# Products into a free PSUM bank around the first image's normalization and squeezes, on one core

## What was changed

`keep_busy(n)` makes 2n float32 products of 128 x 392 (one for each half of the partitions of the result) into the odd PSUM banks, which nothing reads before the first real product there starts them anew. TensorE makes 4 pairs ahead of the first `group_means`, 1 behind it, 3 behind `group_spread` and 15 behind the last squeeze of the first image, all in program order with its other work. Two waits for loads of image 0 stand ahead of the first of them.

```diff
@@ -394,12 +394,25 @@
+            def keep_busy(count):
+
+                for n in range(count):
+                    for h in range(HALVES):
+                        pe.matmul(odd_banks[h * S:(h + 1) * S, 0, 0:QC], wsq_raw[:, 0, :], images[0][:, 0, h, 0:QC],
+                                  start=True, stop=True)
+
             pe.wait_ge(consts_landed, 5 * 16)
+            pe.wait_ge(landed[0][0][0], 16)
+            pe.wait_ge(landed[0][BANDS - 1][KC - 1], 16)
+            keep_busy(4)
             group_means(0)
+            keep_busy(1)
             group_spread(0)
+            keep_busy(3)
             bias_shift(0)
             for n in range(QUARTERS):
                 squeeze(0, 0, n)
+            keep_busy(15)
             pe.wait_ge(weights_ready, 1 + PLANES)
             images_run(pe, period)
```

## The program it belongs to

```python
def _L0_conv_ref(x, squeeze_w, squeeze_b, expand1x1_w, expand1x1_b, expand3x3_w, expand3x3_b):
    s = jax.nn.relu(jnp.einsum('oc,nchw->nohw', squeeze_w, x) + squeeze_b[None, :, None, None])   # 512 -> 64
    e1 = jax.nn.relu(jnp.einsum('oc,nchw->nohw', expand1x1_w, s) + expand1x1_b[None, :, None, None])  # 64 -> 256
    e3 = jax.lax.conv_general_dilated(s, expand3x3_w, window_strides=(1, 1), padding=((1, 1), (1, 1)),
                                      dimension_numbers=('NCHW', 'OIHW', 'NCHW'))                 # 64 -> 256
    e3 = jax.nn.relu(e3 + expand3x3_b[None, :, None, None])
    return jnp.concatenate([e1, e3], axis=1)

x = x + _L0_conv_ref(_gn(x), ...)     # _gn: (g - mean) / sqrt(var + 1e-5) in 32 groups of 16 channels
```

## Baseline

| | |
|---|---|
| time, median of 3 runs | 1540.14 us (1539.99 to 1544.46) |
| the profiled execution: its time, its span | 1542.65 us, 1540.8 us |
| TensorE busy, whole span | 1490.6 us (97%) |
| VectorE, GpSimd, ScalarE busy | 1236.4, 1134.4, 816.9 us |
| mean granted TensorE clock | 0.994 |
| TensorE in the first 100 us: idle for | 23.2 us (until the statistics), 0.7, 2.0, 1.2, 5.3, 2.4, 0.9 us |
| first `group_means` starts at | 23.15 us |
| last constants (`sq_bias_raw`): issued at, to landing | 12.10 us, 9.5 us |
| last `w_low` of VectorE ends at; VectorE's next work | 37.0 us; planes at 42.32 us |

### Its profile

One profiled execution on the slowest core, in us unless ns is written; L12 is line 12 of the kernel. 1 busy time (PEld: TensorE's weight loads), 2 busy tenths in 40 slices (PEclk: granted clock), 3 DMA queues, 4 the chain that ended last, 5 costly groups with the idle time before them and its releaser, 6 DMA issues.

```text
span 1540.8 us, 38179 instructions
## 1 busy us (share of the span) xinstructions
PE 1490.6 (97%) x14592; PEld 1247.9 (81%) x14592; DVE 1236.4 (80%) x2277; ACT 816.9 (53%) x1062; POOL 1134.4 (74%) x589
## 2 busy tenths in 40 slices
PE   2799999999999999999999999999999999999997
PEld 1688889888889888889888889888889887888886
DVE  7787887887888888887887888888888887878852
ACT  1455555555555555555555555555555554555554
POOL 3477787777787777787777887777887776877777
PEclk9899999999999999999999999999999999999999
DMA  9377877778877777877788877778877788777734
GB/s 311 125 280 286 309 271 258 268 278 293 305 266 267 265 281 293 302 266 265 267 283 294 295 257 275 269 288 294 290 263 268 269 293 294 276 251 262 277 141 178
DMA packets 140614, 415.07 MB, mean 269 GB/s; under 512 B 8592, under 2 KB 8976, under 8 KB 140432
## 3 DMA queue, kind: packets, MB, share of 16 engines
q1 hardware_dynamic: 70800, 207.05, 40.1%
q10 hardware_dynamic: 69632, 205.54, 34.8%
HBM read 207.03 MB, written 205.52 MB: 268 GB/s over the span
## 4 chain that ended last, share of the span: by engine, by line
PE 91%; POOL 2%; DVE 2%; DMA 2%; issue 1%; SPq 1%; ACT 1%; POOLq 0%; ACTq 0%; DVEq 0%
PE odd L298 26%; PE squeeze L264 21%; PE even L298 19%; PE shared L298 13%; PE shared L319 6%; PE even L319 2%; PE odd L319 1%; PE squeeze L282 1%; POOL stage L567 1%; DMA image<-expand_w_dram 1%; DVE pieces L618 1%; POOL image L559 1%; DMA image<-x_dram 1%; PE squeeze L272 1%; PE squeeze L276 1%
## 5 line engine op out<-in xcount | busy, mean ns | idle before, releaser
L567 POOL TENSOR_TENSOR stage<-stage,image 128x784 f32<-128x784 f32 x256 | 515.6, 2014 | 287.9 <-ACT stage L461 287.9
L618 DVE BATCH_NORM_STATS2 pieces<-image 128x6 f32<-128x392 f32 x1024 | 497.0, 552 | 26.6 <-DMA image<-x_dram 26.0
L559 POOL TENSOR_TENSOR image<-e_kept,image 128x784 f32<-128x784 f32 x256 | 501.6, 1974 | 7.2 <-ACT e_kept L453 7.2
L461 ACT ACTIVATE stage<-stage,e_bias 128x784 f32<-128x784 f32 x256 | 243.2, 951 | 218.2 <-DVE stage L713 142.0
L264 PE MATMUL squeeze<-image,wsq 128*64 128x392 f32 x2048 | 345.3, 495 | 1.2 <-ACT rows L426 1.2
L264 PEld LDWEIGHTS squeeze<-image,wsq 128*64 128x64 f32 x2048 | 144.8, 138 | 180.8 <-issue 178.9
L298 PE MATMUL odd<-p_high,w_high 64*128 64x398 f32 x1536 | 269.9, 346 | 0.0
L298 PE MATMUL odd<-p_low,w_high 64*128 64x398 f32 x1536 | 266.3, 341 | 0.0
L298 PE MATMUL odd<-p_high,w_low 64*128 64x398 f32 x1536 | 265.9, 341 | 0.0
L453 ACT ACTIVATE e_kept<-shared,e_bias 128x784 f32<-128x784 f32 x160 | 146.6, 916 | 193.6 <-PE shared L319 166.5
L683 DVE TENSOR_TENSOR p_low<-planes,p_high 128x784 fp32r<-128x784 f32 x128 | 155.1, 1212 | 59.7 <-ACT p_high L433 58.3
(11 more groups left out here) (76 smaller groups left out, 2118.5 us busy)
## 6 DMA issues: line engine op xcount, KB each, us to landing
image<-x_dram SPq DMA_DIRECT2D x256, 784.0 KB, 7.5
out_dram<-image ACTq DMA_DIRECT2D x128, 784.0 KB, 5.7
out_dram<-stage ACTq DMA_DIRECT2D x128, 784.0 KB, 4.8
image<-expand_w_dram SPq DMA_DIRECT2D x2, 576.0 KB, 11.6
wsq_raw<-squeeze_w_dram SPq DMA_DIRECT2D x1, 128.0 KB, 12.8
image<-expand_w_dram SPq DMA_DIRECT2D x2, 64.0 KB, 12.1
averager<-group_mean_dram SPq DMA_DIRECT2D x1, 64.0 KB, 9.8
sq_bias_raw<-squeeze_b_dram SPq DMA_DIRECT2D x2, 0.2 KB, 9.5
```

The costliest lines, as they stand in the source:

```text
L461: act.activation(rows_of, rows_of, ACT.Relu, bias=e_bias[:, chunk:chunk + 1]).then_inc(e3_relu, 1)
L559: pool.tensor_tensor(res, e1_kept[j % 2][:, :, :], res, ALU.add).then_inc(e1_out, 1)
L567: pool.tensor_tensor(rows_of, rows_of, x_rows, ALU.add).then_inc(e3_out, 1)
L618: dve.bn_stats(pieces[:, k, 2 * q + h, :], images[b][:, k, h, q * QC:(q + 1) * QC]).then_inc(pieces_done, 1)
```

## Forecast, written ahead of the run

TensorE was taken to run without a stop after the first 70 us, keeping any gain; -2.6 us at the plane near 62.6 us and +0.7 at the front gave -1.9, about 1538.2 us, range 1535.6 to 1541.3.

## Timing with the edit

The edit cost 1.2% of the run time.

The kernel with the change takes 1560.1 us (median of 6 runs, 1556.93 to 1562.03) beside 1541.82 us of the kernel before (6 runs): a ratio of 1.0115, 95% interval 1.0099 to 1.0131. The profiled executions have spans of 1560.2 and 1540.8 us.

The account below looks back on a forecast made before the run.

Parts of the forecast that it names:

- The two stretches at half clock at the start: TensorE from 46.9 to about 51.5 and 62.65 to about 68.5 us, behind idle gaps: a pair every 0.33 us, not 0.18.
- the 15 pairs: Behind the first image's squeezes: 9.9 us, 41.7 to 51.6; first plane 4.6 us late at full clock, first stretch gains nothing.
- the 4 pairs ahead of the group means: At the front: 4 to 5 us of products, means some 3.5 us late, VectorE's chain moved by 0.3 to 1.2 us.
- The sum of these: Whole start: 2.6 us won at the plane held until 62.6 us, 0.7 lost at the front, net -1.9 us.
- Behind that TensorE runs without a stop: After the first 70 us TensorE never stops, so a gain or loss made by then stays to the end.
- The strongest way to a slower kernel: The remaining gap near 62 us still drops the clock while the front is 3 us late: 1543 us.

## Looking back

### Why the prediction missed: the start was right, the rest of the program was taken as fixed

**The cause of the 1.15%.** The change puts 184 instructions into TensorE's program ahead of a loop that branches back three times. TensorE's code comes in transfers of 16,384 bytes, about one for every 250 instructions. In the new place of the loop, the transfer that the taken branch has to wait for starts 1.0 to 1.5 us behind the branch's start, not 1.5 to 2.0 us ahead of it. So the branch takes 3.3 to 4.1 us instead of 0.4 to 1.0. That it waits for this transfer is inferred: in seven kernels all 21 taken branches ended 2.35 to 2.60 us behind its start. Some 24 instructions behind the loop's head TensorE waits again; that a transfer's end stands there is inferred from the place and time of that wait. In these gaps, the first or the second, TensorE's clock falls to half. The three stretches from image to image that hold a branch are 18.6 us longer together, while the start gained 2.3 us. The products' work has no part in it: with all of them cut to 1 column, and the instructions kept in number, the kernel took 1560.5 us beside 1542.9 of before. With the change whole and 72 instructions more, so that the loop stands 256 later, it took 1540.3 us beside 1542.9 (ratio 0.9984, 0.9974 to 0.9993). An earlier schedule is ruled out by the same run, which is as early and has no such gap.

The Trainium skill's page "Runtime: NRT & Kernel Launch", section "Instruction fetch mechanics", says that code is refilled in blocks of 16 KiB (256 instructions), and that a taken branch to a target outside the blocks at hand has to fetch it first. The trace agrees with the size of the blocks: transfers of 16,384 bytes, and a shift of 256 instructions that brought the branches back to 0.7 to 1.1 us. It does not show the branch asking for its target: the transfer that it waits for starts at the same place, 1.4 us behind the branch, when the branch is not taken, and with 128 instructions ahead of the loop taken branches needed 0.35 to 0.40 us with no transfer started in the 9.6 us before them. The same section takes the crossing of a block's end as mostly hidden. Most of the 121 to 125 transfers here leave no gap, but the idle time of 0.4 to 1.5 us some 24 instructions behind the loop's head does not fit it, nor does one of 1.36 us behind the branch that was not taken, in the kernel with 128 instructions ahead of the loop.

**Step by step.**

- The two stretches at half clock at the start, from 46.9 and from 62.65 us, and what ends them: right. After, the granted clock is 1.00 in both, and the plane at 62.9 us runs at full clock. The Trainium skill's page "TensorE: Matmul & The Clock Gate", section "Part 1: The HAM clock gate", has the clock at half behind idleness and at full behind work. The trace agrees with both directions: 0.50 behind 5.3 us of idleness before, 1.00 in the same stretch with products in the gap.
- That the 15 pairs end at 51.6 us, delay the first plane by 4.6 us, and that this is taken up by the gap ahead of the tile at 60.9 us: right. They ended at 51.7, the plane was 4.8 us late, and the tile started at 61.16 instead of 60.91. The cost of a pair was read a little low: 8 pairs in 5.49 us are 0.69 us each and not 0.66, so 10.3 us for 15; they took 10.04.
- That the 4 pairs ahead of the group means would make them 3.5 us late and cost 0.3 to 1.2 us at VectorE's planes: right in kind, too dear. The means were 4.0 us late, but the warm squeezes followed each other without a gap and VectorE's planes started 0.24 us late (42.56 against 42.32).
- The sum of these, 1.9 us faster at the start: near. The second image's group spread came 2.26 us earlier, and with the change whole and the loop 256 instructions later than before the whole kernel was 0.16% faster.
- "Behind that TensorE runs without a stop, so what it gains or loses by then stays to the end": this step failed. It read the old trace, where TensorE indeed has no gap at the three branches, as a property of the schedule. It was one of where the code lies: the branches took 0.43 to 0.96 us and were hidden behind about 1.5 us of work already handed on. The change moved that code, and no price stood for it; it measured 18.6 us in the three stretches with a branch.
- The strongest way to a slower kernel, at 1543 us, was a gap near 62 us that still drops the clock, with the front 3 us late. The front was late, but the clock stayed up. What did slow the kernel was not named, though two things in the old profile pointed at it: a line with 121 code transfers of 16 KB, and a loop of some 5,690 instructions a turn.

**What stays open.** Which place of the loop is bad is known only by samples: 256 instructions cost nothing, 128 at most 0.2% (ratio 1.0012, 1.0002 to 1.0023), 184 cost 18.6 us. Head and end both count: with only the end moved by 184 the branches took 2.2 us on average, and with the change whole and 72 more instructions inside the loop, which moves the end to a good place and leaves the head in the bad one, 2.5 us. Of these two only the latter has the second gap. Why one transfer starts before or after the branch was not found; it comes at the same moment when the branch is not taken (1.4 us behind it, in the fourth turn), so the branch does not ask for it, but waits for it when taken. The program also has a prefetch hint for this branch as the loop's first instruction, and no kernel was run without it. Of the 21.7 us that the profile after loses against its own start, some 3 us lie outside those stretches: 0.6 us in each of two images, and most of the rest in the last four, where the clock is at 0.50 from 1306.9 to 1310.3 us and TensorE waits 2.25 us for VectorE at 1377.0 us, against 1.24 us before. What brings these about was not tested.

### What to carry to other kernels

Instructions added ahead of a loop move its code, and that can cost many times what they do by themselves: when a change to a prologue moves the time, look first for gaps called "issue" at the loop's first product, once for each branch taken. To judge such a change, run it a second time with products of one column added until the loop stands 256 instructions later than before (or with the same instructions and no work), and compare the two; here one gave 0.9984 and the other 1.0112. Keeping TensorE's clock up through a prologue is worth at most half the time of the stretches that it would run at half clock. Here it was 2.3 us of 1540, as what the first stretch would give back went into a wait for VectorE, so any stall that it brings into a loop outweighs it.

### What the hardware showed that was not expected

- A taken branch of TensorE's program took from 0.35 to 4.15 us in these kernels, and 0.09 us when not taken; wherever a code transfer started near it, it ended 2.35 to 2.60 us behind that start (21 branches, seven kernels).
- About 1.5 us of such a branch is hidden in products already handed on; beyond that TensorE is idle.
- Such a stall can bring the granted clock down. With the change it fell to 0.50 once within the first gap (2.37 us) and twice within the second (1.49 and 1.44 us); with products of one column it fell within a single gap of 2.61 us. Behind a single gap of 1.87 us, and behind a pair of 1.17 and 1.70 us, it stayed at 1.00.
- Some 24 instructions behind a branch TensorE can stand a second time, as inferred at a transfer's end: 0.4 to 1.5 us behind the loop's head (1.4 to 1.7 us with the end of the loop moved by 72 more), in eight of the nine taken branches of three kernels, and 1.36 us behind a branch that was not taken. The count of code transfers alone does not tell of it: 125 with the second wait and 122 without, but also 125 in a kernel without it, whose loop is 184 instructions longer.
